# Two convolution layers on one core: staged statistics, a scalar chain on GpSimd, and layer 1 weights built later

### What is the reference?

```python
def _gn(v, G=8, eps=1e-5):
    g = v.reshape(B_, G, C_ // G, H_, W_)
    m = jnp.mean(g, axis=(2, 3, 4), keepdims=True)
    s = jnp.var(g, axis=(2, 3, 4), keepdims=True)
    return ((g - m) / jnp.sqrt(s + eps)).reshape(v.shape)

# x is (8, 16, 512, 512) float32
# layer 0: 3x3 convolution, zero padding, taps of each image from its rotation angle
x = x + _L0_conv_ref(_gn(x), w_fft_real, w_fft_imag, rot_w, rot_b, bn_gamma, bn_beta)
# layer 1: 3x3 convolution, circular padding (by FFT in the reference)
x = x + _L1_conv_ref(_gn(x), weight)
```

### Which lines change?

The sums of the chunks are aggregated in three parts during the image (after chunks 10, 20 and 31), each part leaving a triple of count, mean and summed squares; after the tail one aggregate joins the three triples with the sums of the last two chunks. The Newton turns, the weight factor, the fill value and the edge fill move from VectorE to GpSimd, behind its work on the wrapped rows. VectorE builds the layer 1 weights of an image after the first chunk of the next image, and takes the residual of the next input chunk (`lo0`) ahead of `spread` instead of behind the weights.

```diff
+PARTS = [(0, 10), (10, 20), (20, NFULL - 1)]
...
 # GpSimd, end of each image
                 row_ends(b)
-                pool.sem_inc(wrapped, 1)
+                pool.wait_ge(seeded, b + 1)
+                for turn in range(3):
+                    link(G.tensor_scalar(stat["h"], stat["y"], stat["half"], stat["y"], ALU.mult, ALU.mult))
+                    link(G.tensor_scalar(stat["y"], stat["h"], 1.5, stat["y"], ALU.add, ALU.mult))
+                G.tensor_scalar(stat["alpha"], stat["y"], X1S, gnp[:, 4, b:b + 1], ALU.mult, ALU.mult
+                                ).then_inc(alpha_ready, 1)
+                link(G.tensor_scalar(stat["cc"], stat["d"], stat["M"], gnp[:, 5, b:b + 1], ALU.add, ALU.mult))
+                link(G.tensor_copy(chl[:, 0:1], stat["cc"]))
+                link(G.tensor_tensor(chl[:, 1:2], stat["cc"], chl[:, 0:1], ALU.subtract))
+                at_ = x1_slot(b * NCH + NFULL)
+                for part in range(2):
+                    last = G.tensor_copy(x1[:, part, at_ + TAIL:at_ + EDGE],
+                                         chl[:, part:part + 1].to_broadcast([P, EDGE - TAIL]))
+                last.then_inc(wrapped, 1)
...
 # VectorE
-            def most_sums():
-
-                return post(V.bn_aggr(sm[:, 0:2], stats[:, 0:CB * NFULL * 6]))
+            def part_sums(k):
+
+                lo, hi = PARTS[k]
+                triple = stats[:, PART_AT + 3 * k:PART_AT + 3 * k + 3]
+                after(post(V.bn_aggr(triple[:, 1:3], stats[:, CB * lo * 6:CB * hi * 6])))
+                return post(V.tensor_scalar(triple[:, 2:3], triple[:, 2:3], float(CH * (hi - lo)), None, ALU.mult))
...
             def moments(b):
 
-                k1 = post(V.bn_aggr(sm[:, 2:4], stats[:, CB * NFULL * 6:]))
...
+                after(post(V.bn_aggr(sm[:, 0:2], stats[:, PART_AT:])))
...
             def weights1(b):
 
-                at_ = x1_slot(b * NCH + NFULL)
-                for part in range(2):
-                    V.tensor_copy(x1[:, part, at_ + TAIL:at_ + EDGE], chl[:, part:part + 1].to_broadcast([P, EDGE - TAIL]))
-                after(post(V.scalar_tensor_tensor(wtmp1[:, :], w132[:, :], s1["alpha"], id1s[:, :], ALU.mult, ALU.add)))
+                ve.wait_ge(alpha_ready, b + 1)
+                after(post(V.scalar_tensor_tensor(wtmp1[:, :], w132[:, :], stat["alpha"], id1s[:, :], ALU.mult, ALU.add)))
                 high(wc1[:, b % 2], wtmp1, 0)
...
+                if g == ALL:
+                    weights1(B - 1)
                 if g >= ALL:
                     continue
...
                     moments(b)
                     lo1(g)
+                    if g + NX < ALL:
+                        lo0(g + NX)
                     if g + NX + 1 < ALL:
                         pad(g + NX + 1)
-                    if b == 0:
-                        lo0(g + NX)
                     spread(b)
-                    weights1(b)
-                    if b > 0 and g + NX < ALL:
-                        lo0(g + NX)
                 else:
                     if g + NX < ALL:
                         lo0(g + NX)
                     lo1(g)
-                if n == NFULL - 1:
-                    after(most_sums())
+                    if n == 0 and b > 0:
+                        weights1(b - 1)
+                for k, (_, hi) in enumerate(PARTS):
+                    if n == hi:
+                        after(part_sums(k))
```

More of the change, by code:

```diff
@@ L47 @@
 VALID = NPIX // 8
+PARTS = [(0, 10), (10, 20), (20, NFULL - 1)]
+PART_AT = CB * (NFULL - 1) * 6
+STATS = PART_AT + 3 * len(PARTS) + (CB + 1) * 6
 PXP = NPIX // P
@@ L114, in conv_program @@
         id1s = sb("id1s", [P, 256])
-        stats = sb("stats", [P, (CB * NFULL + 1) * 6])
+        stats = sb("stats", [P, STATS])
         gnp = sb("gnp", [P, 6, B])
@@ L188, in conv_program @@
         l1_ready = sem("l1_ready")
+        seeded = sem("seeded")
+        alpha_ready = sem("alpha_ready")
         bias_ready = sem("bias_ready")
@@ L201, in conv_program @@
         block = ctx.enter_context(nc.Block())
+        stat = {name: sm[:, k:k + 1] for k, name in enumerate(
+            ("A1", "V1", "fA", "E1", "kp", "d", "u", "spare", "A", "Q", "M", "neg", "v", "half", "seed", "y", "h", "cc",
+             "alpha"))}
         def taps_out(eng, b, signal):
@@ L416, in _ @@
                         pe.wait_ge(st_in, b + 1)
-                        nc.tensor.matmul(ps[:, CB * ((job - 3) % SLOTS) + 1, 0:2], c("gm"), sm[:, 12:14],
+                        nc.tensor.matmul(ps[:, CB * ((job - 3) % SLOTS) + 1, 0:2], c("gm"), sm[:, 8:10],
                                          start=True, stop=True).then_inc(st_pe, 1)
@@ L842, in sums @@
                 for k in range((writes(n) + BANK - 1) // BANK):
-                    at_ = (n * CB + k) * 6
+                    at_ = (n * CB + k) * 6 + (3 * len(PARTS) if n >= NFULL - 1 else 0)
                     ins = V.bn_stats(stats[:, at_:at_ + 6], acc[:, k * BANK:min((k + 1) * BANK, writes(n))])
@@ L871, in weights0 @@
                     low(wc0[:, b % 2], wtmp, 1).then_inc(w0_ready, 1)
[L873 to L877, removed]
-            def most_sums():
-                return post(V.bn_aggr(sm[:, 0:2], stats[:, 0:CB * NFULL * 6]))
-            def moments(b):
-                k1 = post(V.bn_aggr(sm[:, 2:4], stats[:, CB * NFULL * 6:]))
[L886 to L892, removed]
+            def part_sums(k):
[3 more added lines that the diff above has]
+                return post(V.tensor_scalar(triple[:, 2:3], triple[:, 2:3], float(CH * (hi - lo)), None, ALU.mult))
@@ new lines, in moments @@
+            def moments(b):
+                post(V.tensor_scalar(stat["d"], gnp[:, 0, b:b + 1], -X1S, stat["kp"], ALU.mult, ALU.add))
+                after(post(V.bn_aggr(sm[:, 0:2], stats[:, PART_AT:])))
+                post(V.tensor_scalar(stat["E1"], stat["A1"], stat["A1"], stat["V1"], ALU.mult, ALU.add))
+                post(V.tensor_scalar(stat["fA"], stat["A1"], FOUT / VALID, None, ALU.mult))
+                k4 = post(V.tensor_scalar(stat["A"], stat["A1"], FOUT / VALID, stat["d"], ALU.mult, ALU.subtract))
@@ L893, in moments @@
                 after(k4)
-                k6 = post(V.tensor_scalar(s1["fE"], s1["E2"], TAIL / VALID, s1["E1"], ALU.mult, ALU.add))
+                k5 = post(V.tensor_scalar(stat["u"], stat["fA"], stat["A"], stat["d"], ALU.add, ALU.mult))
                 after(k5)
-                k7 = post(V.tensor_scalar(s1["u"], s1["fA"], s1["A"], s1["d"], ALU.add, ALU.mult))
-                after(k7)
-                V.tensor_scalar(s1["Q"], s1["fE"], s1["u"], None, ALU.subtract).then_inc(st_in, 1)
+                V.tensor_scalar(stat["Q"], stat["E1"], FOUT / VALID, stat["u"], ALU.mult, ALU.subtract).then_inc(st_in, 1)
@@ L903, in spread @@
                 ve.wait_ge(st_pe, b + 1)
-                after(post(V.tensor_copy(s1["M"], got[:, 0:1])))
-                V.tensor_scalar(s1["neg"], s1["M"], s1["M"], got[:, 1:2], ALU.mult, ALU.subtract).then_inc(st_read, 1)
+                after(post(V.tensor_copy(stat["M"], got[:, 0:1])))
+                V.tensor_scalar(stat["neg"], stat["M"], stat["M"], got[:, 1:2], ALU.mult, ALU.subtract).then_inc(st_read, 1)
                 ve.wait_ge(st_read, b + 1)
-                k1 = post(V.tensor_scalar(s1["v"], s1["neg"], -1.0, GN_EPS * X1S * X1S, ALU.mult, ALU.add))
@@ L908, in spread @@
-                post(V.tensor_scalar(s1["half"], s1["neg"], 0.5, -0.5 * GN_EPS * X1S * X1S, ALU.mult, ALU.add))
-                k2 = post(V.tensor_scalar(bias[:, 2 + b % 2:3 + b % 2], s1["M"], 1.0 / X1S, None, ALU.mult))
+                k1 = post(V.tensor_scalar(stat["v"], stat["neg"], -1.0, GN_EPS * X1S * X1S, ALU.mult, ALU.add))
+                post(V.tensor_scalar(bias[:, 2 + b % 2:3 + b % 2], stat["M"], 1.0 / X1S, None, ALU.mult))
                 after(k1)
-                k3 = post(V.tensor_scalar(seed, s1["v"].bitcast(I32), 1, None, ALU.arith_shift_right))
@@ L912, in spread @@
[L912 to L922, removed]
@@ L923, in spread @@
-                after(post(V.tensor_scalar(s1["alpha"], s1["y"], X1S, gnp[:, 4, b:b + 1], ALU.mult, ALU.mult)))
+                k2 = post(V.tensor_scalar(stat["seed"].bitcast(I32), stat["v"].bitcast(I32), 1, None, ALU.arith_shift_right))
+                post(V.tensor_scalar(stat["half"], stat["neg"], 0.5, -0.5 * GN_EPS * X1S * X1S, ALU.mult, ALU.add))
+                after(k2)
+                V.tensor_scalar(stat["y"].bitcast(I32), stat["seed"].bitcast(I32), -1.0, float(0x5f3759df), ALU.mult, ALU.add
+                                ).then_inc(seeded, 1)
@@ L941, in biased @@
                                 bias[:, 2 + b % 2:3 + b % 2], ALU.mult, ALU.add).then_inc(bias_ready, 1)
+            for k, (lo, hi) in enumerate(PARTS):
+                post(V.memset(stats[:, PART_AT + 3 * k:PART_AT + 3 * k + 1], float(CH * (hi - lo))))
+            after(steps[0])
             for g in range(NX):
@@ L957, in _ @@
                 if n == NFULL:
```

(2 more changed lines are left out.)

### Where does the old version spend its time?

The page is one execution under the profiler, slowest core; times in us unless marked ns, Lnnn a source line. Parts: engine busy times, 40 slices in busy tenths (PEclk is TensorE's granted clock), DMA queues, the critical chain, the costliest instruction groups (busy, mean ns, idle before and its releaser), DMA issues.

```text
span 1863.2 us, 65217 instructions
## 1 busy us (share of the span) xinstructions
PE 1665.9 (89%) x29275; PEld 1246.1 (67%) x29275; DVE 1446.1 (78%) x2291; ACT 1134.3 (61%) x944; POOL 80.8 (4%) x261
## 2 busy tenths in 40 slices
PE   6888888276679998999999899989998999899899
PEld 5778887133345555887688668866785668566766
DVE  6889999589987887778787878787878787877700
ACT  6887888235546665665666566656665666566434
POOL 0000000200010000000000000000000000000100
PEclk9999999689989999999999999999999999999999
DMA  9999999144436655665666556556665666566245
GB/s 387 421 422 422 422 421 421 38 131 134 129 114 206 203 196 173 210 199 161 206 201 202 183 173 225 198 175 205 208 197 164 207 200 200 171 205 205 118 175 205
DMA packets 101974, 411.57 MB, mean 221 GB/s; under 512 B 17139, under 2 KB 19688, under 8 KB 85352
## 3 DMA queue, kind: packets, MB, share of 16 engines
q1 hardware_dynamic: 101064, 407.88, 62.2%
q0 software_dynamic: 672, 0.08, 0.1%
HBM read 271.82 MB, written 136.07 MB: 219 GB/s over the span
## 4 chain that ended last, share of the span: by engine, by line
PE 66%; DVE 22%; issue 6%; DMA 5%; ACT 1%; SPq 1%; DVEq 0%; POOL 0%; ACTq 0%; POOLq 0%
PE ps L376 33%; PE ps L369 31%; DVE x L577 6%; DMA x<-x_pix 5%; DVE nat L796 3%; DVE stats L844 3%; DVE x L809 2%; DVE sm L881 1%; ACT x L445 1%; PE ps L320 0%; PE ps L321 0%; DVE sm L921 0%; DVE ps L815 0%; PE ps L328 0%; DVE sm L922 0%
## 5 line engine op out<-in xcount | busy, mean ns | idle before, releaser
L369 PE MATMUL ps<-nat,wc 64*64 64x512 f16 (+1 forms) x12480 | 1280.0, 381 | 96.2 <-DVE nat L796 40.6
L376 PE MATMUL ps<-x,wc 64*64 64x512 f16 (+2 forms) x12585 | 1265.2, 377 | 7.6 <-issue 7.1
L369 PEld LDWEIGHTS ps<-nat,wc 64*64 64x64 f16 x12480 | 725.1, 108 | 309.8 <-issue 78.8
L376 PEld LDWEIGHTS ps<-x,wc 64*64 64x64 f16 x12585 | 737.9, 107 | 188.2 <-issue 8.9
L467 ACT ACTIVATE nat<-xin,gnp 128x1024 f16<-128x1024 f32 (+1 forms) x264 | 299.7, 1136 | 335.3 <-PE ps L369 321.2
L477 ACT ACTIVATE x<-ps,gnp 128x1024 f16<-128x1024 f32 (+1 forms) x264 | 289.7, 1097 | 214.3 <-DVE stats L844 214.2
L488 ACT ACTIVATE outb<-ps,bias 128x1024 f32<-128x1024 f32 (+1 forms) x264 | 289.5, 1097 | 86.0 <-PE ps L376 71.8
L809 DVE SCALAR_TENSOR_TENSOR x<-ps,gnp,x 128x1024 f16<-128x1024 f32 (+1 forms) x264 | 333.1, 1262 | 6.1 <-ACT x L477 5.9
L844 DVE BATCH_NORM_STATS2 stats<-ps 128x6 f32<-128x512 f32 (+1 forms) x520 | 335.9, 687 | 0.1
L796 DVE SCALAR_TENSOR_TENSOR nat<-xin,gnp,nat 128x1024 f16<-128x1024 f32 (+1 forms) x264 | 331.8, 1257 | 1.8 <-ACT nat L467 1.6
L320 PE MATMUL ps<-x 128*128 128x129 f16 x2048 | 257.4, 226 | 60.0 <-DVE x L577 59.8
(11 more groups left out here) (134 smaller groups left out, 196.6 us busy)
## 6 DMA issues: line engine op xcount, KB each, us to landing
x<-x_pix SPq DMA_DIRECT2D x128, 1024.0 KB, 13.6
xin<-x_tiles SPq DMA_DIRECT2D x256, 512.0 KB, 3.8
out<-outb SPq DMA_DIRECT2D x256, 512.0 KB, 4.1
xin<-x_tiles SPq DMA_DIRECT2D x8, 192.5 KB, 2.4
out<-outb SPq DMA_DIRECT2D x8, 192.5 KB, 3.5
w<-taps_scratch SPq DMA_DIRECT2D x64, 8.0 KB, 1.8
w<-taps_scratch SPq DMA_DIRECT2D x32, 16.0 KB, 2.4
taps_scratch<-x POOLq DMA_DIRECT2D x21, 3.0 KB, 2.0
```

The lines of the kernel that those rows point to most:

```text
L369: return nc.tensor.matmul(ps[64 * kind:64 * kind + 64, bank, 0:w], lhs, nat[rows, xhl, a:a + w], start=first, stop=last)
L376: ins = nc.tensor.matmul(ps[64 * kind:64 * kind + 64, bank, done:done + part], lhs, x1[rows, xhl, z:z + part], start=first and done == 0, ...
```

### How fast was the old version?

| what | value |
| --- | --- |
| median of 3 runs | 1865.82 us (1863.42 to 1867.4) |
| the profiled execution | 1864.99 us, span 1863.2 us |
| TensorE busy | 1665.9 us, 89% |
| VectorE busy | 1446.1 us, 78% |
| ScalarE busy | 1134.3 us, 61% |
| GpSimd busy | 80.8 us, 4% |

### What happened to the run time?

New time over old: 0.9889, so faster.

The changed kernel takes 1845.3 us (median of 4 runs, 1844.45 to 1846.19) where the kernel before takes 1865.76 in the same runs: a ratio of 0.9889, 95% interval 0.9873 to 0.9904, so 1.1% faster and clear of noise. The profiled execution has a span of 1842.8 us, 20.4 less than before.

A forecast was written before the change was run, and what follows sets the result against it. TensorE, busy 89% of the span, stalls once per image, where VectorE is the limit. Six boundaries at 5.3 us give 32, the first about 3, the last loses about 0.5: sum 34 us, so 1832 us, range 1822 to 1846.

The forecast's parts named there:

- VectorE's path loses 5.2 us: Last aggregate to next image's first residual: smaller aggregate, shorter moments, 4.1 us of chain gone; residual ends near 1061.
- The waits: TensorE at each boundary: 4.93 us and 0.4 for the moments go, 2.0 left, about 1.6 for the second chunk.
- The stretch at half the granted clock: TensorE after the 4.93 us wait: some 4 us at half rate, costing about 2 us, counted as won per boundary.
- An interval was to shrink by 5.3 us: Per boundary: 4.93 + 2.0 + 0.4 less 2.0 of waits left; six of them 32 us.
- The first boundary was to win 3 us: First boundary, without layer 1 on TensorE: about 3 us net of the added aggregates.
- The last boundary was to lose 0.5 us: Last boundary, where GpSimd's chain follows its row work: a loss of about 0.5 us.
- It would end slower if GpSimd's small instructions took 1.25 us each: Edge ready near 1072, TensorE waits 8 us and drops its rate at all eight boundaries: 1875 us; chance of slower 0.04.
- 2.2 us of room: Edge fill on GpSimd at the boundary shown: ready by 1061.5, before layer 1 asks at 1063.7.

### Why was the prediction right in direction and too large?

It forecast 1832 us (1822 to 1846) and the kernel takes 1845.3: faster, by 20.4 us (1.1%) and not by 34. The main cause of the gain is that VectorE comes to the residual of the next image's first chunk 5.2 us sooner, and that residual gives back an accumulator for which TensorE waited: TensorE's idle time in the 50 us behind an image's last full residual fell from 6.57 to 2.92 us. The main cause of the shortfall is that the stretch at half the granted clock behind that place stayed at all six middle boundaries.

The six intervals from one image's last full residual to the next's, behind the second to the seventh image (177.76 to 174.15 us each), give 21.6 us; with 0.7 won at the first image, 1.2 in the stretch ahead of the first residual, which differs by as much between kernels that are alike there, and 3.1 lost at the end, that makes the 20.4 of the spans.

The later weights are the part without which the rest gained nothing: with the weights alone put back early the changed kernel took 1871.5 us, more than the kernel before, because VectorE then stood 4.60 us for the factor from GpSimd. They are not the whole: the kernel before with its weights and edge fill built later and nothing else changed took 1854.2 us, but its idle time fell only to 5.49 us, and the larger part of that gain was the half rate, which showed at one of six boundaries instead of all.

Point by point:

- **VectorE's path loses 5.2 us.** Right in the sum: from the last aggregate to the first residual it went from 15.4 to 10.2 us. The terms named, 1.0 for the aggregate, 0.25 for the moments and 4.1 for the chain to the weights, add up to 5.4, not 5.2; they measured 0.95, nothing and 4.4, with 0.2 lost elsewhere.
- **The waits.** Right in mechanism and size: TensorE's 4.93 us for the residual of the next image's first chunk and 0.4 for the moments were to go, about 2.0 to stay, 1.6 of it for the second chunk's residual, behind the weights. Measured: none for the first, 1.90 for the second, and a fall of 3.65 us in all. With the weights left out for five images the 1.90 us wait was gone and their intervals shrank from 174.2 to 171.5 us, 1.0 of it idle time and 1.7 the half rate.
- **The stretch at half the granted clock, 2.0 us a boundary, was counted as won. This step failed.** The prediction took it that the half rate leaves with the 4.93 us wait. The 1.90 us wait brought it too, at all six boundaries of the changed kernel, at a cost of 1.71 us in place of 2.05. An interval was to shrink by 5.3 us and shrank by 3.6; six times the 1.7 between them is 10 of the 14 us that are missing. By the Trainium skill, TensorE: Matmul & The Clock Gate, section "What's actually happening", the gate looks at how busy TensorE has been, on a schedule that runs free of the kernel. The trace agrees as far as it goes: the same kernel, delayed once ahead of the first image, reached the first of the six boundaries 1.9 us later and the second 0.9 us later, and showed there the same waits, 1.90 and 2.14 us, with the rate full. Those two intervals were 1.2 us shorter than the four with the half rate, which began within 0.3 us of where they do in the changed kernel. What would put a boundary on the good side on purpose was not tried. The four timed runs of the changed kernel lie within 1.8 us at mean granted clocks of 0.965 to 0.968, and those of the kernel with the turns on VectorE, which has no fall at these boundaries, at 0.972 to 0.973; so the fall seems to repeat from run to run, and why is open.
- **The first boundary was to win 3 us.** It won 0.7. The first image, in which VectorE is the limit, takes 127.55 us from its first residual to that of its last full chunk in place of 124.83, and the interval behind it gave back 3.41. With one aggregate in place of three parts the same stretch of the first image took 125.06. GpSimd's chain shows at this boundary too: TensorE waited 5.82 us for the edge fill, where its wait at the start of layer 1 had been 2.93.
- **The last boundary was to lose 0.5 us.** It lost 3.1. GpSimd's chain runs undisturbed there up to the factor (the next fence), but what layer 1 waits for was in place 11.9 us after the last full residual began, and now comes 13.5 us after it, with no layer 0 work left to cover it, and the half rate around the wait costs 3.0 us in place of 1.5. With the Newton turns back on VectorE the end took 104.9 us, as before.
- **It would end slower if GpSimd's small instructions took 1.25 us each.** They take 0.19 to 0.34 us alone, where the forecast took 0.20, and up to 1.34 beside some of VectorE's, so that at the middle boundaries the factor comes 3.7 to 3.9 us after GpSimd's work on the wrapped rows, and not 2.8 as at the last image, and VectorE stands 0.6 to 0.9 us for it. The edge is in place just in time: at the fourth image at 1053.62, 0.25 us before TensorE's first matmul that reads it, where 2.2 us of room were forecast. GpSimd gave no gain in time by the turns: with them back on VectorE the kernel took 1841.9 us.

GpSimd's timeline at the end of the last image, where VectorE has nothing else to do, and TensorE's wait there:

```profile
1742.83 0.74 POOL L529 COPY x<-x 128x257 f16<-128x257 f16 x2
1743.69 0.34 POOL L570 TENSOR_SCALAR sm<-sm 128x1 f32<-128x1 f32 x1
...
1746.11 0.27 POOL L572 TENSOR_SCALAR sm<-sm,gnp 128x1 f32<-128x1 f32 x1
1746.48 0.63 POOL L574 TENSOR_SCALAR sm<-sm,gnp 128x1 f32<-128x1 f32 x1
...
1747.76 0.74 POOL L579 COPY x<-chl 128x259 f16<-128x259 f16 x2
```

```profile
1748.55 31.79 PE L385 MATMUL ps<-x,wc 64*64 64x386 f16 x536 [6.42 <-POOL x L579]
```

The row work ends at 1743.57, the factor is there at 1746.38 and the edge at 1748.50; TensorE has waited 6.42 us for it, where it waited 4.20 before.

In idle time the other parts can be told apart in part. From the 5.49 us with the late weights and edge fill alone to 2.92 is 2.57; with the turns back on VectorE 0.99 of it came back, and with one aggregate in place of three parts 1.19. What is left, 0.4 us, would be the edge fill on GpSimd, an estimate that takes the parts to add up, which no run tests. In the total times the half rate covers these differences.

### What carries over to other kernels?

Find the instruction that gives an accumulator back, and move what stands ahead of it on its engine to where the next one is not yet asked for; here the later weights alone took 9.6 us off (1863.8 to 1854.2 in the same runs, the larger part of it half rate), moving the Newton turns between the engines changed nothing that the intervals tell, and with the staged statistics and the chain on GpSimd but the weights in their old place the kernel lost 0.4%. When a wait on TensorE is shortened rather than removed, do not count the half-rate stretch behind it as won: read the granted clock behind the shorter waits of the same trace first. A chain that hides under other work at the middle boundaries shows at the first and the last (waits of 5.82 and 6.42 us on its edge fill).

### What did the runs show of the hardware?

The same wait of 1.90 us on TensorE (2.1 at two of them) was followed by half the granted clock at all six middle boundaries of the changed kernel, at four of six when the kernel was delayed once (the rate stayed full at the two that came 1.9 and 0.9 us later), and at two of six with one aggregate in place of three. With the turns on VectorE, two waits of 1.3 to 1.7 and 1.1 to 1.4 us, some 4 us apart, brought no fall at any of six.

A GpSimd instruction on one column took 0.26 us or 1.17 us. GpSimd's timeline at the end of the fourth image of the changed kernel:

```profile
1047.91 0.34 POOL L570 TENSOR_SCALAR sm<-sm 128x1 f32<-128x1 f32 x1
1048.35 1.17 POOL L571 TENSOR_SCALAR sm<-sm 128x1 f32<-128x1 f32 x1
1049.62 0.34 POOL L570 TENSOR_SCALAR sm<-sm 128x1 f32<-128x1 f32 x1
1050.07 0.26 POOL L571 TENSOR_SCALAR sm<-sm 128x1 f32<-128x1 f32 x1
```

The long one starts at 1048.35 and ends at 1049.52, and VectorE's line L818, with both inputs in SBUF, runs from 1048.13 to 1049.39; during line L831 (1049.64 to 1050.92), which reads one input from PSUM, GpSimd's instructions keep their 0.26 to 0.34 us. By the Trainium skill, SBUF — State Buffer, section "Who interferes with whom", "A DVE instruction with two SBUF inputs contends with a GpSimd instruction that reads SBUF"; the trace agrees, with 0.9 us lost in this chain at each middle boundary. With the weights put back early line L818 does not run beside the turns: all 24 instructions of line L571 take 0.26 us there, and from the second image on the factor comes 2.8 us after the row work. Without the 0.9 us the factor, which came at 1051.51, would by an estimate from these rows have been there at 1050.6, ahead of VectorE's asking at 1050.92. The row work pays too: a pair of adds at 1043.96 took 1.27 us beside line L818 (1043.73 to 1045.00), and 0.36 in the kernel before, where that line came later.
